# Linear attention's states computed on two column halves of TensorE's array, its outputs on four 64 by 64 quarters

## The edit

The state of a pair is now computed as two products, one for each head: its 64 columns of `k` go into one half of the array's columns, its 65 columns of `v` are streamed, and the two halves' results lie above one another in PSUM as 128 by 65. One product with a matrix of zeros first sets all 130 columns, and the products add to it. `kv` keeps only the wanted blocks (128 by 2 by 65), copied by one VectorE instruction. An output of a pair and a tile is now four products of 64 by 64 with 65 columns: row half n holds head n of the pair, column half m takes 64 of the tile's 128 tokens; head 0 goes to one PSUM bank and head 1 to the next. A step `o` makes two tiles and takes two banks, so the list has 16 of them in place of 32, at the places of every second before (the second of each two); all else stands in the same order.

```diff
# SCHEDULE: of each two steps "o" of a chunk the first is taken out of the list; nothing else moves
...
@@ -94,7 +94,7 @@
         "W": [("W", c + (j < 3), j) for c in (-1, *chunks) for j in range(len(PIECES)) if 0 <= c + (j < 3) < CH],
         **{s: [(s, c, n) for c in chunks for n in range(2)] for s in ("k", "v", "q", "oT")},
         "kv": [("kv", c) for c in chunks],
-        "o": [("o", c, t) for c in chunks for t in tiles],
+        "o": [("o", c, n) for c in chunks for n in range(2)],
         "y": [("y", n, half) for n in range(CH // 2) for half in range(2)],
         **{s: [(s, h) for h in range(FH)] for s in ("sa", "sb", "za", "zb")},
         **{s: [(s, p) for p in range(PAIRS)] for s in ("sc", "zc", "AV")},
@@ -127,16 +127,15 @@
 
 
 def takes_part(e, s):
-    if s[0] == "o" and e == "dve":
-        return s[2] % 2 == 1
     return e in ENGINES[s[0]].split()
 
 
 ORDER = order()
 OWN = {e: [s for s in ORDER if takes_part(e, s)] for e in ("pe", "act", "dve", "pool")}
 INDEX = {e: {s: n for n, s in enumerate([s for s in OWN[e] if s[0] not in FETCHES])} for e in OWN}
-RING = OWN["pe"]
-RING_AT = {s: n for n, s in enumerate(RING)}
+BANKS = {"o": 2}
+RING = [s for s in OWN["pe"] for _ in range(BANKS.get(s[0], 1))]
+RING_AT = {s: RING.index(s) for s in OWN["pe"]}
 Z_AT = {s: n for n, s in enumerate([s for s in ORDER if s[0] in ("za", "zb", "zc")])}
 LAST_Z = max(Z_AT, key=Z_AT.get)
 SPLIT_IN_3 = [s for s in ORDER if s[0] in ("qf", "kf", "vf")]
@@ -171,6 +170,7 @@
         block_no = sb("block_no", [P, NB - E, E])
         first_place = sb("first_place", [P, E])
         further_place = sb("further_place", [P, E])
+        nought = sb("nought", [P, 1], BF16)
         row = sb("row", [P, 1])
         warm = sb("warm", [P, 1 + len(SWITCHES)])
 
@@ -211,7 +211,7 @@
         k = sb("k", [P, NT, CW])
         q = sb("q", [P, CP, S])
         v = sb("v", [P, NT, HC, VW])
-        kv = sb("kv", [P, CP, 2 * VW])
+        kv = sb("kv", [P, CP, VW])
         norm = sb("norm", [P, 2, HC])
         rnorm = sb("rnorm", [P, 2, HC])
 
@@ -296,7 +296,7 @@
         xj_in, put = [sem(f"xj_in{n}") for n in range(XR)], [sem(f"put{n}") for n in range(YR)]
         stacks_in, m_in = [sem(f"stacks_in{b}") for b in range(2)], [sem(f"m_in{b}") for b in range(2)]
         back_in, stored = [sem(f"back_in{t}") for t in range(NT)], sem("stored")
-        CONSTANTS, STACKED = 25, 16 * 2 * 6
+        CONSTANTS, STACKED = 26, 16 * 2 * 6
 
         class Waits:
 
@@ -310,8 +310,8 @@
                     self.seen[e] = count
                     self.eng.wait_ge(progress[e], count)
 
-        def bank(s):
-            return ring[:, RING_AT[s] % R, :]
+        def bank(s, n=0):
+            return ring[:, (RING_AT[s] + n) % R, :]
 
         def place_in_pT(s):
 
@@ -440,6 +440,7 @@
             count(further_place[:], [[-P, E]], base=(E - 1) * P)
             count(row[:], [[0, 1]], 1)
             count(number, [[P, NT]], 1)
+            pool.memset(nought[:], 0.0).then_inc(constants, 1)
             for one in (before, ones, upto):
                 pool.memset(one[:], 1.0).then_inc(constants, 1)
             pool.wait_ge(constants, CONSTANTS - 4)
@@ -536,13 +537,10 @@
 
             def ring_free(s):
 
-                n = RING_AT[s]
-                if n >= R:
-                    user = RING[n - R]
-                    if user[0] == "o":
-
-                        user = ("o", user[1], user[2] | 1)
-                    w.on("dve" if takes_part("dve", user) and user not in Z_AT else "act", user)
+                for n in range(RING_AT[s], RING_AT[s] + BANKS.get(s[0], 1)):
+                    if n >= R:
+                        user = RING[n - R]
+                        w.on("dve" if takes_part("dve", user) and user not in Z_AT else "act", user)
 
             def scores(to, h, i, start=True):
 
@@ -598,17 +596,28 @@
                 elif kind == "kv":
                     w.on("act", ("k", s[1], 1))
                     w.on("act", ("v", s[1], 1))
+                    pe.wait_ge(constants, CONSTANTS)
+                    nc.tensor.matmul(to[:, 0:CP * VW], ident_16[:], nought[:].to_broadcast([P, CP * VW]), start=True, stop=False)
                     for p in range(CP):
-                        last = plain(to[:, p * 2 * VW:(p + 1) * 2 * VW], lambda t: k[:, t, p * P:(p + 1) * P],
-                                     lambda t: v[:, t, 2 * p:2 * p + 2, :], NT)
+                        for t in range(NT):
+                            for n in range(2):
+                                here = slice(LD * n, LD * (n + 1))
+                                last = nc.tensor.matmul(to[here, p * VW:(p + 1) * VW], k[:, t, p * P + LD * n:p * P + LD * (n + 1)],
+                                                        v[:, t, 2 * p + n, :], start=False, stop=p == CP - 1 and t == NT - 1,
+                                                        tile_position=(0, LD * n))
                 elif kind == "o":
                     w.on("act", ("q", s[1], 1))
                     w.on("dve", ("kv", s[1]))
-                    for p in range(CP):
-                        last = plain(to[:, p * 2 * VW:(p + 1) * 2 * VW], lambda _: q[:, p, s[2] * P:(s[2] + 1) * P],
-                                     lambda _: kv[:, p, :], 1)
+                    for t in (2 * s[2], 2 * s[2] + 1):
+                        for p in range(CP):
+                            for m in range(2):
+                                for n in range(2):
+                                    here, rows = slice(LD * n, LD * (n + 1)), slice(LD * m, LD * (m + 1))
+                                    at, t0 = (t % 2 * CP + p) * VW, t * P + LD * m
+                                    last = nc.tensor.matmul(bank(s, n)[rows, at:at + VW], q[here, p, t0:t0 + LD], kv[here, p, :],
+                                                            start=True, stop=True, tile_position=(LD * n, LD * m))
                 elif kind == "oT":
-                    w.on("dve", ("o", s[1], NT - 1))
+                    w.on("dve", ("o", s[1], 1))
                     last = transposes(to, o, s[2])
                 elif kind == "y":
 
@@ -785,7 +794,7 @@
                     last = copy(v[:, at, :, 0:LD], src.rearrange("p (t h d) -> p t h d", t=2, h=HC))
                 elif kind == "q":
                     if s[1]:
-                        w.on("pe", ("o", s[1] - 1, NT - 1))
+                        w.on("pe", ("o", s[1] - 1, 1))
                     last = copy(q[:, s[2], :], src, ACT.Relu)
                 elif kind == "oT":
                     if s[1] >= 2:
@@ -930,26 +939,23 @@
                     last = nc.vector.tensor_tensor(heads[2], left, heads[1], ALU.subtract)
                 elif kind == "kv":
                     if s[1]:
-                        w.on("pe", ("o", s[1] - 1, NT - 1))
+                        w.on("pe", ("o", s[1] - 1, 1))
                     else:
                         dve.wait_ge(constants, CONSTANTS)
 
-                    for n in range(2):
-                        here, at = slice(LD * n, LD * (n + 1)), VW * n
-                        both = src[here, 0:CP * 2 * VW].rearrange("p (c n) -> p c n", c=CP)
-                        last = nc.vector.tensor_copy(kv[here, :, at:at + VW], both[:, :, at:at + VW])
+                    last = nc.vector.tensor_copy(kv[:], src[:, 0:CP * VW].rearrange("p (c n) -> p c n", c=CP))
                 elif kind == "o":
 
-                    tiles = (s[2] - 1, s[2])
                     if s[1]:
                         w.on("pe", ("oT", s[1] - 1, 1))
-                    heads = [bank(("o", s[1], t))[:, 0:HC * VW].rearrange("p (h n) -> p h n", h=HC) for t in tiles]
+                    heads = [bank(s, n)[:, 0:HC * VW].rearrange("p (m e) -> p m e", e=VW) for n in range(2)]
+                    to = o[:, 2 * s[2]:2 * s[2] + 2, :].rearrange("p t (c n d) -> p (t c) n d", c=CP, n=2)
                     for n in range(2):
                         ins = nc.vector.tensor_scalar(norm[:, n, :], heads[n][:, :, LD], 1e-06, None, ALU.max)
                     link(ins)
                     link(nc.vector.reciprocal(rnorm[:], norm[:]))
-                    for n, t in enumerate(tiles):
-                        last = nc.vector.tensor_tensor(o[:, t, :].rearrange("p (h d) -> p h d", h=HC), heads[n][:, :, 0:LD],
+                    for n in range(2):
+                        last = nc.vector.tensor_tensor(to[:, :, n, :], heads[n][:, :, 0:LD],
                                                        rnorm[:, n, :].unsqueeze(2).to_broadcast([P, HC, LD]), ALU.mult)
                 elif kind == "oT":
                     hi, lo = (part[:, s[2], :] for part in oT[s[1] % 2])
```

More of the change, by code:

```diff
@@ L72 @@
     ln ln1 xs xs xs xs wf xn xn xn xn x2T x2T wf W xT xT qf W kf W km k W v wf kf k v qf q kv W sa sa sa zf sb sc sb k
[L73 to L81, removed]
+    sa sa sb k sb sc sc sb W W sc q sa sb sa W sb W v o sb W sa W v o mp W vf kv sa mx sb vf v sb W oT sb sb v sc zc
```

(8 more changed lines are left out.)

## What the kernel has to compute

```python
# x: (8, 512, 256); every core has one of the 8 rows; all in float32
xn = layernorm(x)

# linear attention, H = 32 heads, D = 64
q, k, v = relu(proj(Wq)), relu(proj(Wk)), proj(Wv)      # (b, h, s, 64)
kv = einsum('bhsd,bhse->bhde', k, v)                    # state of a head: 64 x 64
qkv = einsum('bhsd,bhde->bhse', q, kv)
normalizer = einsum('bhsd,bhd->bhs', q, k.sum(axis=2))
out = qkv / clip(normalizer, 1e-06)
attn = out.transpose(...).reshape(b, s, 2048) @ Wo + bo

# block with causal softmax attention (16 heads of 16) and a mixture of 8 experts, top 2
h = softmax_attention(rmsnorm(xn) * w_ln1); y = xn + h @ Wo2.T
ffn = y + sum over the top 2 experts of  p_e * Wd_e(silu(Wg_e z) * (Wu_e z)),  z = rmsnorm(y) * w_ln2

return x + attn + ffn
```

## Where the time went without the edit

| | |
|---|---|
| time before, median of 3 runs | 312.05 us (313.8, 312.05, 300.66) |
| profiled execution, its own time | 299.86 us |
| its span (slowest core, core 3) | 298.1 us |
| spans of the 8 cores | 295.1 to 298.1 us |
| mean granted TensorE clock | 0.971 to 0.986 |
| TensorE matmul (PE) busy | 275.7 us, 92% |
| TensorE weight load (PEld) busy | 249.4 us, 84% |
| VectorE (DVE) busy | 166.0 us, 56% |
| ScalarE (ACT) busy | 132.5 us, 44% |
| chain that ended last | PE 69%, DMA 10%, DVE 8%, issue 7% |

### Its profile

One profiled execution on the slowest core, in us unless ns is written; L12 is line 12 of the kernel. 1 busy time (PEld: TensorE's weight loads), 2 busy tenths in 40 slices (PEclk: granted clock), 3 DMA queues, 4 the chain that ended last, 5 costly groups with the idle time before them and its releaser, 6 DMA issues.

```text
span 298.1 us, 5745 instructions; the slowest of 8 cores (295.1 to 298.1 us)
## 1 busy us (share of the span) xinstructions
PE 275.7 (92%) x2307; PEld 249.4 (84%) x2307; DVE 166.0 (56%) x390; ACT 132.5 (44%) x243; POOL 87.3 (29%) x102
## 2 busy tenths in 40 slices
PE   7697899999999999999999997999949999999964
PEld 2496579888979989899999997999949988999954
DVE  2879998999998857865759521421120311120435
ACT  6883045387786897796248311122202112223120
POOL 7252046230004441010136840024050244441410
PEclk9999599999999999999999999999987999999998
DMA  6849998210001465049124337466995299875043
GB/s 147 236 89 213 326 221 193 86 37 2 2 0 42 106 176 178 5 137 287 37 73 85 114 74 178 143 225 229 298 299 219 44 338 334 286 251 197 33 122 109
DMA packets 19338, 45.99 MB, mean 154 GB/s; under 512 B 4624, under 2 KB 11920, under 8 KB 17264
## 3 DMA queue, kind: packets, MB, share of 16 engines
q0 software_dynamic: 3408, 28.62, 29.1%
q1 hardware_dynamic: 15472, 16.95, 23.6%
q10 hardware_dynamic: 432, 0.05, 0.1%
HBM read 36.87 MB, written 5.55 MB: 142 GB/s over the span
## 4 chain that ended last, share of the span: by engine, by line
PE 69%; DMA 10%; DVE 8%; issue 7%; ACT 3%; SPq 1%; POOL 0%; DVEq 0%; ACTq 0%
PE ring L529 31%; PE ring L524 24%; DMA qstack<-x_places 6%; PE ring L550 3%; DMA qstack<-we,weight_row 3%; PE ring L555 3%; PE ring L672 3%; PE ring L558 2%; DVE kstack L904 2%; PE ring L534 2%; DMA x_rows<-x 2%; DVE qk_parts L924 1%; PE ring L708 1%; DVE qk_parts L923 1%; DVE exps L922 1%
## 5 line engine op out<-in xcount | busy, mean ns | idle before, releaser
L470 POOL TENSOR_TENSOR Wa_lo<-raw_a,Wa_hi 128x512 fp32r<-128x512 f32 x32 | 42.2, 1328 | 117.3 <-ACT Wa_hi L734 117.1
L734 ACT ACTIVATE exps<-ring 128x512 f16<-128x512 f32 (+1 forms) x97 | 52.1, 614 | 41.2 <-PE ring L529 30.6
L524 PE MATMUL ring<-Wa_hi,xT_hi 128*128 128x256 f32 x128 | 38.3, 299 | 0.0
L524 PE MATMUL ring<-Wa_lo,xT_hi 128*128 128x256 f32 x128 | 36.4, 284 | 0.0
L524 PE MATMUL ring<-Wa_hi,xT_lo 128*128 128x256 f32 x128 | 36.4, 284 | 0.0
L985 DVE TENSOR_TENSOR exps<-exps 128x512 f16<-128x512 f32 x40 | 30.5, 772 | 9.5 <-ACT exps L734 9.1
L1087 DVE TENSOR_TENSOR exps<-ring,exps 128x512 f32<-128x512 f32 x15 | 10.4, 692 | 37.2 <-PE ring L529 37.2
L878 DVE TENSOR_REDUCE minus_max<-ring 128x1 f32<-128x512 f32 (+3 forms) x56 | 26.0, 530 | 0.1
L734 ACT ACTIVATE kstack<-ring,share_of 128x256 f32<-128x256 f32 x15 | 7.1, 474 | 41.7 <-PE ring L529 41.7
L524 PEld LDWEIGHTS ring<-Wa_hi,xT_hi 128*128 128x128 f32 x128 | 24.8, 194 | 0.5
L524 PEld LDWEIGHTS ring<-Wa_lo,xT_hi 128*128 128x128 f32 x128 | 24.8, 194 | 0.1
(11 more groups left out here) (209 smaller groups left out, 624.4 us busy)
## 6 DMA issues: line engine op xcount, KB each, us to landing
raw_a<-wa SPq DMA_DIRECT2D x32, 256.0 KB, 3.5
qk_parts<-we POOLq DMA_DIRECT2D x2, 1536.0 KB
qstack<-we POOLq DMA_DIRECT2D x2, 1536.0 KB
kstack<-we POOLq DMA_DIRECT2D x2, 1536.0 KB, 12.7
exps<-we POOLq DMA_DIRECT2D x2, 1536.0 KB
x_places<-exps POOLq DMA_DIRECT2D x1, 1950.0 KB, 9.5
qstack<-x_places SPq DMA_DIRECT2D x15, 128.0 KB
qstack<-qk_parts SPq DMA_DIRECT2D x12, 128.0 KB, 3.0
```

What stands on the lines that cost most here:

```text
L470: last = nc.gpsimd.tensor_tensor(Wa[1][:, c % 2, j, :], raw_a[:, j, :], Wa[0][:, c % 2, j, :].bitcast(F32), ALU.subtract)
L524: last = nc.tensor.matmul(to, left(a, c), right(b, c), start=n == 0, stop=n == len(pairs) - 1)
L734: return nc.scalar.activation(to, src, func, **kw)
```

## Measured

The edit saved 1.1% of the run time.

The changed kernel takes 301.4 us in the median of 20 runs (297.0 to 322.5), the kernel before 307.6 us in the median of 20 (300.5 to 328.0). Compared like with like the ratio is 0.989, 95% interval 0.985 to 0.993: about 3.3 us faster.

What follows compares the result with a forecast made beforehand. TensorE, busy 92% of the span, bounds the kernel. Weighted between -5 us (overlap by two) and +16 (none), +3, plus +3 for borders, with expert waits swallowing part: from 300.7 us to 304.5 us, range 295 to 317.

Steps and rivals of the forecast that it cites:

- Pace set by the weight load: TensorE's float32 records at 130 columns or fewer: paced by loading 128 weight columns, 117 ns each; half the columns, 58 ns.
- States: State products, 32 half records a chunk for 16: 1.87 us one after another, about 1.0 overlapping, zeros' product adding 0.1.
- Outputs: Output products, 64 quarter records a chunk: 3.7 us one after another, 1.9 two at a time, against 1.8 before.
- both records of a float32 product go to the same quarter: Output products on quarters: overlap was therefore expected mostly between neighbours of different quarters; no size of its own.
- The case of no overlap: States and outputs with divided records one after another: +0.1 and +1.9 us a chunk, +16 us over 8 chunks.
- overlap by two: Divided records running two at a time: states -0.8 us, outputs +0.1 us a chunk, about -5 us over 8 chunks.
- The strongest way to the other side: All halves and quarters at once, cheap borders: outputs and states 1.0 us a chunk each, -13 us on TensorE, about 291.
- Borders: Array emptying at both borders of 24 changed steps: 48 times 0.16 us, 7.7 us; half taken, +3 us on the path.
- Expert waits: Two stretches where the chain waits for expert data, 13.1 and 9.0 us, swallow part of any gain or loss.

## Looking back

### Why the prediction missed the direction

The prediction was 304.5 us, 1.3% slower than the shortest run before; the kernel became 1.1% faster, about 297.4 us on the same base. That lies in the stated range, 295 to 317 us, which took in the case that came true; the middle of it had the wrong sign.

**Pace set by the weight load, 58 ns a record for half the columns.** Right, though the pace of full records was misread: 117 ns is 1.87 us by 16, and the 1.87 us hold the last load to its end. From start to start full records are 112 ns apart (16 in 1.79 us), with 130 streamed columns as with 8. Records of 64 weight columns and 65 streamed ones follow each other at 58 ns, about half of that, whenever they must follow each other. The Trainium skill, "TensorE: Matmul & The Clock Gate", section "LDWEIGHTS (loading the stationary operand)", says that the load goes by the columns and not by the rows; the 64-row and the 128-row records at the same 58 ns agree.

**States: 0.8 us less a chunk if halves overlap by two.** The mechanism was right: the records start in pairs. The size was 0.52 to 0.61 us, 1.23 for 1.75 to 1.84 us a step, since borders and the product of zeros take 0.13 us more than was set aside (1.23 for the 1.1 us counted), and the full step took 1.75 to 1.84 and not 1.87.

**Outputs: all four quarters at once would need less than 25 ns a record, which was not expected.** This is one of the two steps that failed. The floor was taken from 16-bit records that all use the whole array, and they follow each other on it. Quarter records run side by side: four start 7 ns apart, every 58 ns, 15 ns each. A chunk's outputs take 1.44 us with borders for 1.80, where between 1.9 and 3.7 had been counted. That it is the running side by side, and nothing else about small records, was shown by order alone: with the records of one quarter standing together the same 32 took 1.47 us for 0.63. That both records of a float32 product go to the same quarter did not hinder it. The Trainium skill, "TensorEngine Tiling (Array Packing)", section "Key Properties", says that different tiles can load and multiply in parallel; the trace agrees.

**The case of no overlap (+16 us), weighted in the middle.** It did not occur, and it alone turned the forecast's sign: the sum with overlap by two was -5 us, about -2 with the borders, and the weight on no overlap made it +3, with the borders +6. This is the other step that failed, and the dearer one.

**The strongest way to the other side: all run at once, 1.0 us a chunk for outputs and for states, about 291 us.** This was the mechanism that came true. Its size was too large: a chunk's outputs take 1.44 us and a step of the states 1.23, so that 7 to 8 us and not 13 came off TensorE's time, and less than half of it reached the end.

**Borders: 0.16 us each, 7.7 us in all, half of that on the path.** There is a price, and it was put too high: 0.09 us at each of the 48 borders, 4.3 us of TensorE's time; the second record behind a divided step came up to 0.06 us late on top of that. The Trainium skill, "TensorEngine Tiling (Array Packing)", section "Key Properties", says that a change of mode drains TensorE; a gap of 0.21 us where 0.12 is usual agrees with that. The saving of 7 to 8 us is counted with the 0.09 us.

**Expert waits swallow part of it.** Right, and more than said. The main cause of the measured 3.3 us is that the linear attention's steps take TensorE 7 to 8 us less and that TensorE's own work is what ends last between the last split of the row maxima (m_parts) and the read of the logits: that stretch fell from 64.57 to 62.63 us on every core, 1.9 us, 1.1 of it by the states and 0.8 by the outputs when each was changed alone. With 5.3 us of TensorE's products computed twice in that stretch it grew by 5.1 us on the cores without a pause. Its nine steps account for the 1.9 us. Measured from the record ahead of a step to the second record behind it, the same on every core, the six steps of the outputs became 0.14, 0.17, 0.17, 0.22, 0.12 and 0 us shorter (0.83 in all) and the three of the states 0.55, 0.51 and 0.06 us (1.12 in all). The sixth step of the outputs gave nothing because the products behind it wait for ScalarE's `exps`, here on core 0 after the change:

```profile
135.98 0.89 PE L530 MATMUL ring<-wf_o,exps 128*128 128x256 f32 x3 [0.15 <-ACT exps L743]
```

Of the profiled cores' mean of 3.2 us, another 0.2 us stand just ahead of the last `y`, and 0.8 us are the clock of that `y`, of which more below. The rest of what TensorE was spared went as follows:

- Ahead of the last m_parts stand three steps of the states and four of the outputs. The mean fell by 0.5 us (88.4 to 87.8), less than the cores differ (86.7 to 89.9 after); TensorE also waits there for DMAs and VectorE, and what the steps gave was not separated.
- The step of the states just before the logits stood in the shadow of ScalarE. It got 0.6 us shorter, and from the transposes to the logits' product the time fell by only 0.14 us, 2.66 to 2.52 (0.06 to the second record of that product). The timeline of core 0 after, then before:

```profile
145.26 1.03 PE L535 MATMUL ring<-ident,x_rows 128*128 128x128 f32 x8
...
146.28 1.15 PE L605 MATMUL ring<-v,k 128*64 128x65 f32 x32
...
147.05 0.58 ACT L743 ACTIVATE fo<-ring 128x512 f32<-128x512 f32 x1
...
147.78 1.92 PE L530 MATMUL ring<-raw_r,fo 128*128 128x8 f32 x16 [0.35 <-ACT fo L743]
```

```profile
147.90 1.04 PE L534 MATMUL ring<-ident,x_rows 128*128 128x128 f32 x8
...
148.77 1.95 PE L529 MATMUL ring<-v,k 128*128 128x130 f32 x16
...
150.56 1.85 PE L529 MATMUL ring<-raw_r,fo 128*128 128x8 f32 x16
```

  ScalarE copies the transposes `fo`, with a weight copy between the two; the logits' product waits for the second one. Before, the states covered that wait.
- From the logits to the last scatter VectorE's ranking and GpSimd's scatters end last: one step of the states and two of the outputs are shorter there, and the stage is 0.4 us longer in the mean, all of it on cores whose clock fell. On four of eight cores the granted clock fell right at the logits, behind the new wait; those took 20.5 to 20.7 us for that stage, the other four 19.7 to 19.9, as all eight did before. Core 5 after, and core 5 before at the same work:

```profile
149.40:152.90 3.50, 3.50 (x10) 2.73 (x10) 2.65 (x23) 1.37 (x2) 0.00 (x0) 0.55 0.30 77
```

```profile
154.10:157.60 3.50, 3.50 (x29) 2.83 (x29) 2.67 (x24) 1.04 (x2) 0.00 (x0) 1.00 0.35 91
```

  A clock of 0.55 is 1.2 GHz for nearly all of it. No core showed this before, and none with the outputs alone on quarters; with the states alone on halves two of the six cores did that had come there at the full clock, and in each of the three other kernels with halves four of eight. That the new wait is the cause is argued from this and was not tested by itself.
- From the last scatter to the last put, with the transfers of expert data, one step of the states and four of the outputs are shorter, and nothing of it is seen (30.3 and 78.1 us before, 30.1 and 78.3 after; the second 75 to 82 by core).

**What stays open.** 0.8 us of the mean comes from the last `y`, which ran at the full clock on six cores for three before. Ahead of it TensorE waits 1.4 us for VectorE in both kernels. Whether the shorter last steps keep the clock up, or it was chance, one profile of each doesn't say; where the last steps were made longer (repeated, or ordered by quarters) 7 and 8 of 8 cores dropped, and with the states alone changed, which leaves the last steps as before, 6 of 8; with the outputs alone changed it was 4 of 8 (two of them at 0.81, as for the 100 us before), and with the early steps repeated 3 of 8.

### What to carry to other kernels

Where a product of float32 fills only blocks of the array, count its records in waves: with neighbours in different quarters four of them cost one weight load of half the columns (58 ns here), and with neighbours in the same quarter four loads, so the order of the loops decides between a gain and a loss (0.63 us for the 32 records of a step in one order, 1.47 in the other, 0.90 for the full products). Each switch between full and divided records cost 0.09 us here, so put many divided ones together. Then ask for each shortened step what it had been covering: here the step ahead of the logits hid a ScalarE copy, and its shortening brought a wait in place of time, and half of the cores had a lower clock behind it.

### What the runs showed of the hardware that was not expected

- Two halves of columns that share all their rows also run side by side (pairs 7 ns apart, every 58 ns). The Trainium skill, "TensorE: Matmul & The Clock Gate", section "The mechanism", says that a weight load overlaps a running product only when their row groups differ; here the measurement decides, as the loads of a pair, on the same 128 rows, start 7 ns apart, and those of the next pair 48 ns later, while the first pair's products run (0.27 us by their modelled ends). The same section gives 4 ns between neighbours; 7 ns were measured.
- TensorE can stand still without a wait that the profile shows. Ahead of the logits it did so inside a step of the outputs on five cores: on four with early steps repeated (0.3 to 1.1 us, on both dies) and on one with the outputs alone on quarters (0.6 us). On these five a transfer of the instruction queue (16 KB) ran late, starting at 137.3 to 139.0 us, and TensorE went on 1.2 to 1.6 us after its end; on the other four cores with early steps repeated it had started at 134.6 to 134.9 us. This speaks for a late supply of instructions; no run changed the supply alone.
- A second kind of pause stands in the stage of GpSimd's scatters. With the changed kernel the four cores of one die had 0.7 to 0.8 us from the last record of the states' step at 162 to 166 us to the next record, which the profile puts down to "issue" on two of them and to VectorE on two. The kernel before has 0.11 us on every core, the outputs alone on quarters 0.3 to 0.45 us on the same four, and the states alone on halves 0.4 to 0.6 us on the six cores at the full clock, of both dies. With that step repeated such gaps grew to 0.5 to 1.4 us each. No transfer of the instruction queue ends at a fixed time ahead of these; their cause stays open.
